# Result's moments and normalized rows taken straight from its banks, with T's first four tiles on two banks

**Profiler page.** The page is one execution under the profiler, slowest core; times in us unless marked ns, Lnnn a source line. Parts: engine busy times, 40 slices in busy tenths (PEclk is TensorE's granted clock), DMA queues, the critical chain, the costliest instruction groups (busy, mean ns, idle before and its releaser), DMA issues.

```text
span 1093.9 us, 25352 instructions
## 1 busy us (share of the span) xinstructions
PE 1079.5 (99%) x10090; PEld 906.4 (83%) x10090; DVE 722.7 (66%) x1364; ACT 537.7 (49%) x962; POOL 282.9 (26%) x249
## 2 busy tenths in 40 slices
PE   8999999999999999999999999999999999999997
PEld 6888788888888888888888888888888888888886
DVE  7685766766666575765757666575765757666545
ACT  4663563635446363563635546363463735546351
POOL 1533221231322213222232312213222222312200
PEclk9999999999999999999999999999999999999999
DMA  7000100100010000100100010000100001010000
GB/s 262 2 22 22 41 24 20 41 20 19 22 40 22 20 19 22 40 22 20 38 12 30 22 40 22 20 19 22 40 22 20 21 20 40 22 40 3 1 20 20
DMA packets 26860, 32.59 MB, mean 30 GB/s; under 512 B 4432, under 2 KB 23376, under 8 KB 26448
## 3 DMA queue, kind: packets, MB, share of 16 engines
q1 hardware_dynamic: 26400, 31.93, 8.9%
q10 hardware_dynamic: 432, 0.26, 0.1%
HBM read 23.80 MB, written 8.39 MB: 29 GB/s over the span
## 4 chain that ended last, share of the span: by engine, by line
PE 97%; DVE 2%; ACT 1%; issue 0%; DMA 0%; POOL 0%; DVEq 0%; POOLq 0%
PE bank L389 18%; PE bank L390 17%; PE bank L394 17%; PE bank L381 8%; PE bank L383 8%; PE bank L382 8%; PE bank L602 5%; PE bank L625 5%; PE bank L529 2%; PE bank L516 2%; PE bank L547 2%; PE bank L572 1%; PE bank L709 1%; PE bank L407 0%; PE bank L429 0%
## 5 line engine op out<-in xcount | busy, mean ns | idle before, releaser
L920 ACT ACTIVATE cat_hi<-bank 128x512 fp32r<-128x512 f32 x128 | 76.6, 598 | 128.9 <-PE bank L394 128.9
L1034 DVE SCALAR_TENSOR_TENSOR cat_lo<-bank,cat_hi 128x512 fp32r<-128x512 f32 x128 | 86.4, 685 | 40.9 <-ACT cat_hi L920 39.9
L885 ACT ACTIVATE T<-bank 128x512 f32<-128x512 f32 x128 | 75.6, 593 | 75.9 <-PE bank L394 75.9
L1034 DVE SCALAR_TENSOR_TENSOR U_lo<-bank,U_hi 128x512 fp32r<-128x512 f32 x128 | 78.0, 681 | 43.1 <-ACT U_hi L914 43.1
L389 PE MATMUL bank<-hT_hi,g_lo 128*128 128x512 f32 x256 | 102.8, 402 | 0.0
L383 PE MATMUL bank<-cat_hi,aw_hi 128*128 128x512 f32 (+1 forms) x272 | 102.6, 377 | 0.0
L382 PE MATMUL bank<-cat_hi,aw_lo 128*128 128x512 f32 (+1 forms) x272 | 102.6, 377 | 0.0
L381 PE MATMUL bank<-cat_lo,aw_hi 128*128 128x512 f32 (+1 forms) x272 | 102.6, 377 | 0.0
L1380 POOL TENSOR_TENSOR probs<-probs,den 128x512 f32<-128x512 f32 x64 | 67.0, 1058 | 132.8 <-DVE den L1125 132.8
L390 PE MATMUL bank<-U_hi,wt_hi 128*128 128x512 f32 x256 | 100.1, 391 | 0.0
L389 PE MATMUL bank<-U_hi,wt_lo 128*128 128x512 f32 x256 | 100.0, 390 | 0.0
(11 more groups left out here) (182 smaller groups left out, 2771.9 us busy)
## 6 DMA issues: line engine op xcount, KB each, us to landing
y<-in_x SPq DMA_DIRECT2D x16, 512.0 KB, 3.6
out<-res SPq DMA_DIRECT2D x15, 512.0 KB, 3.0
x_raw<-in_xT SPq DMA_DIRECT2D x14, 512.0 KB, 3.3
W_nat<-in_Wn SPq DMA_DIRECT2D x1, 1028.0 KB, 7.4
attn_nat<-in_attn SPq DMA_DIRECT2D x1, 1024.0 KB, 9.2
adjS_u<-in_adjS SPq DMA_DIRECT2D x32, 32.0 KB, 2.8
raw_A<-in_AwT SPq DMA_DIRECT2D x1, 1024.0 KB, 9.1
x_second<-in_xT SPq DMA_DIRECT2D x1, 512.0 KB, 10.5
```

The lines of the kernel that those rows point to most:

```text
L885: take(act.activation(T[:, n % DC, n // DC, :], bank[:], ACT.Copy), "B", f"T{n}", g)
L920: act.activation(cat_hi[:, n, :], bank[:], ACT.Relu).then_inc(cat_hi_ready, 1)
L1034: return dve.scalar_tensor_tensor(out=out, in0=bank, scalar=bias, in1=hi.bitcast(F32), op0=op, op1=ALU.subtract)
```

**Timings so far.**

| | us |
|---|---|
| median of 3 runs | 1097.38 |
| lowest and highest of them | 1095.69, 1097.69 |
| the profiled execution, its own time | 1095.9 |
| its span in the trace | 1093.9 |
| TensorE busy (matmul) | 1079.5 (99%) |
| VectorE busy | 722.7 (66%) |
| ScalarE busy | 537.7 (49%) |
| GpSimd busy | 282.9 (26%) |

**Computes.**

```python
def _layernorm(x, axis=-1, eps=1e-05):
    m = jnp.mean(x, axis=axis, keepdims=True)
    v = jnp.var(x, axis=axis, keepdims=True)
    return (x - m) / jnp.sqrt(v + eps)

# attention (_L0_gnn_ref): softmax(q k^T * SCALE + mask) v, projected by Wo
# graph layer (_L1_gnn_ref), h of shape (128, 64, 256), H = 4 heads:
Wh = jnp.einsum('bni,hoi->bhno', h, W) + bW[None, :, None, :]
e = jnp.einsum('bhno,hop->bhnp', Wh, attn)
scores = jnp.einsum('bhnp,bhmp->bhnm', e, Wh)
A_mat = jnp.tanh(jnp.where(adj[:, None, :, :], scores, 0.0))
hp = jax.nn.relu(jnp.einsum('bhnm,bhmo->bhno', A_mat, Wh))
cat = jnp.transpose(hp, (0, 2, 1, 3)).reshape(hp.shape[0], hp.shape[2], -1)
ha = cat @ A_w.T
hf = h @ fc_w.T
coeff = jax.nn.sigmoid(hf @ g1_w.T + ha @ g2_w.T + gbias)
# result of the layer: hf * coeff + ha * (1.0 - coeff)

x = _layernorm(x + _L0_gnn_ref(x, adj, adj, ...), axis=-1)
x = _layernorm(x + _L1_gnn_ref(x, adj, ...), axis=-1)
```

**Patch.** VectorE takes the moments of Result directly from banks R0 and R1 instead of from res. GpSimd forms one more row, from2 = -mean * rstd, with two operations. ScalarE no longer copies Result to res at the end of the turn; in the next turn, after its copy of T2, it writes the four normalized rows of 128x256 from the banks to res, as rstd * value + from2, and then gives both banks back. VectorE's four normalizing operations are gone. In the turn's table T2 and T3 stand on banks 4 and 5, where T0 and T1 were, and T4 and T5 on 6 and 7, which Result holds; the later tiles are moved along. In the last turn, where Result has banks 0 and 1, ScalarE's writes stand after T5.

```diff
-BODY = ("T0:4 score0:0 score1:1 score2:2 score3:3 T1:5 T2:6 T3:7 T4:4 T5:5 T6:6 T7:7 hf0:4 adj0:5 adj1:6 v0:0 v1:1 "
-        "probT0:2 probT1:3 probT2:0 probT3:1 U000:7 U001:4 U010:5 U011:6 U100:2 U101:3 U110:0 U111:1 attn0:7 attn1:4 "
-        "hf1:5 cat0:6 cat1:2 cat2:3 cat3:7 y0:0 y1:1 cat4:4 cat5:5 cat6:6 cat7:7 ha0:4 ha1:5 z0:6 z1:7 hT0:2 hT1:3 ")
+BODY = ("T0:4 score0:0 score1:1 score2:2 score3:3 T1:5 T2:4 T3:5 T4:6 T5:7 T6:4 T7:5 hf0:6 adj0:7 adj1:4 v0:0 v1:1 "
+        "probT0:2 probT1:3 probT2:0 probT3:1 U000:5 U001:6 U010:7 U011:4 U100:2 U101:3 U110:0 U111:1 attn0:5 attn1:6 "
+        "hf1:7 cat0:4 cat1:2 cat2:3 cat3:5 y0:0 y1:1 cat4:6 cat5:7 cat6:4 cat7:5 ha0:6 ha1:7 z0:4 z1:5 hT0:2 hT1:3 ")
 TURN = listed(BODY + "q0:0 q1:1 k0:2 k1:3 R0:6 R1:7")
...
             def res_out(g):
+
                 if later(g):
                     act.wait_ge(stored, g * 16)
                     carried(act)
+                act.wait_ge(from2_ready, g + 1)
+                carried(act)
+                for p in range(NP):
+                    bank = bank_of("B", f"R{p // 2}", g)
+                    ins = act.activation(res[:, p, :], bank[:, p % 2 * D:p % 2 * D + D], ACT.Identity,
+                                         bias=from2[:, p:p + 1], scale=rstd2[:, p:p + 1])
+                    ins.then_inc(out_ready, 1)
                 for q2 in range(2):
-                    bank = await_tile(act, "B", f"R{q2}", g)
-                    take(act.activation(res[:, 2 * q2:2 * q2 + 2, :], pairs_of(bank), ACT.Copy), "B", f"R{q2}", g)
+
+                    act.wait_ge(out_ready, g * NP + 2 * q2 + 2)
+                    act.sem_inc(taken[place_of("B", f"R{q2}", g)[0]], 1)
...
                 for n in range(KC):
                     T_out(B, n)
-                    if A is None and n == 3:
-                        res_out(B - 1)
                     if A is not None and n in EXP_AFTER:
                         exps(A, EXP_AFTER.index(n))
+                    if (n == 5 if A is None else n == 2) and later(B):
+                        res_out(B - 1)
...
                 if more:
                     queries(A + 1)
                     keys(A + 1)
-                    res_out(B)
...
             def result_moments(g):
-                for q2 in range(2):
-                    await_taken(dve, "B", f"R{q2}", g)
-                moments(g, res, stats2, mv2, stats2_ready, mv2_ready)
-
-            def result_normalized(g):
-                dve.wait_ge(rstd2_ready, g + 1)
                 for p in range(NP):
-                    dve.tensor_scalar(res[:, p, :], res[:, p, :], mv2[:, p, 0:1], rstd2[:, p:p + 1], ALU.subtract,
-                                      ALU.mult).then_inc(out_ready, 1)
+                    if p % 2 == 0:
+                        bank = await_tile(dve, "B", f"R{p // 2}", g)
+                    dve.bn_stats(stats2[:, p, :], bank[:, p % 2 * D:p % 2 * D + D]).then_inc(stats2_ready, 1)
+                dve.wait_ge(stats2_ready, g * NP + NP)
+                carried(dve)
+                for p in range(NP):
+                    dve.bn_aggr(mv2[:, p, :], stats2[:, p, :]).then_inc(mv2_ready, 1)
...
                 if A is not None:
                     shift(A, 0)
-                if later(B):
-                    result_normalized(B - 1)
                 if A is not None:
                     shift(A, 1)
...
                 pool.tensor_tensor(rstd2[:], rstd2[:], half[:], ALU.pow).then_inc(rstd2_ready, 1)
+                pool.tensor_scalar(from2[:], mv2[:, :, 0], -1.0, None, ALU.mult).then_inc(neg2, 1)
+                pool.wait_ge(rstd2_ready, g + 1)
+                pool.wait_ge(neg2, g + 1)
+                carried(pool)
+                pool.tensor_tensor(from2[:], from2[:], rstd2[:], ALU.mult).then_inc(from2_ready, 1)
```

More of the change, by code:

```diff
@@ L142, in stage_kernel @@
         mv1, mv2 = (sb(n, [P, NP, 2]) for n in ("mv1", "mv2"))
-        rstd1, rstd2, var1, from1 = (sb(n, [P, NP]) for n in ("rstd1", "rstd2", "var1", "from1"))
+        rstd1, rstd2, var1, from1, from2 = (sb(n, [P, NP]) for n in ("rstd1", "rstd2", "var1", "from1", "from2"))
         W_nat = at("W_nat", [P, DC * H2, D + 1], F32, r_cat)
@@ L199, in stage_kernel @@
         zeros_ready = sem("zeros_ready")
+        neg2, from2_ready = sem("neg2"), sem("from2_ready")
         def carried(eng):
```

**After the run.** Run time went up by 0.61%.

| | before | after |
|---|---|---|
| median of six runs, us | 1097.19 | 1102.91 |
| lowest and highest, us | 1095.69, 1097.69 | 1102.49, 1106.63 |
| span of the profiled execution, us | 1093.9 | 1101.4 |
| TensorE (matmul) busy, us | 1079.5 (99%) | 1083.3 (98%) |
| VectorE busy, us | 722.7 (66%) | 697.6 (63%) |

The ratio of after to before is 1.0061, with a 95% interval of 1.0051 to 1.0072: the kernel became slower by 5.7 us. The clock granted to TensorE is 0.998 in both profiles.

A forecast was written before the change was run, and what follows sets the result against it. The prediction took TensorE to bound the kernel: a 1.4 us wait of T4 in each of 14 turns, 14 x 1.4 = 19 us, on 1097 us gave 1116 us, 1.7% slower, range 1106 to 1122 us.

The forecast's parts named there:

- TensorE bounds the kernel, and only a new wait on TensorE counts: Whole kernel: TensorE holds 97% of the chain that ended last, so work taken from VectorE, ScalarE or GpSimd gains nothing.
- The moments and GpSimd's row are not the limit: Turn starting at 579.3: moments start about 1.1 us earlier, from2 is ready near 583.4; ScalarE's order is the limit.
- T4 waits in each of 14 turns: Where Result meets the next group's T: T4 starts near 588.0, a 1.4 us TensorE wait; T5 to T7 add none.
- Both banks are given back only after all four writes: ScalarE after T2's copy: increments stand behind the loop, so Result's banks come free when four writes end near 587.64.
- A release early enough to cost nothing: T4's bank: far faster writes or release ahead of 586.5 keep 1097 us; chance of the same time 0.06.
- The smaller terms: Before T4: T2's copy 585.41 to 586.01, writes 0.41 us each back to back, handover 0.2 us, first weight load 0.2 us.
- The last turn adds little: Last turn: Result has other banks there, so it adds little; no size given.

**Why the prediction missed: the wait was foreseen, its release was put two writes too late.**

The prediction was 1116 us with a range from 1106 to 1122 us, and 1102.91 us was measured, 0.6% slower than before instead of 1.7%.

The main cause of the slowdown is that T4, a tile of six matmuls early in each turn, now stands on the bank that Result holds, and TensorE waits for ScalarE's normalized writes to release it. TensorE's table of waits shows 14 new waits on the instruction that gives the bank back. T4 starts 0.44 us late in a turn and takes 0.13 us longer, 0.57 us x 14 = 8.0 us. With the writes moved one place up in ScalarE's list and all else kept, the wait was gone and the kernel took 1094.75 us, 8.2 us less.

Point by point:

- *TensorE bounds the kernel, and only a new wait on TensorE counts.* Right. VectorE's busy time fell by 25 us, from 722.7 to 697.6 us, and nothing of it came back: the kernel without the wait took 1094.75 us, and the kernel before with only the new table of banks 1094.96 us, although the first has the lighter VectorE.
- *The moments and GpSimd's row are not the limit.* Right in the 14 turns. The forecast had GpSimd's row ready 4.1 us after T0's first matmul (583.4 against 579.30); it was ready after 4.04 us (586.95 against 582.91), and the writes began only 2.6 us later, behind T2's copy.
- *T4 waits in each of 14 turns.* Right: 14 waits, none of them absorbed, and T5 to T7 followed without another, as forecast.
- *Both banks are given back only after all four writes.* This is the step that failed. The increments do stand behind the loop of writes in ScalarE's list, but the first of them, which gives back the bank that T4 wants, waits for a count of two completed writes; only the second waits for four. ScalarE's list had gone on past all four writes and handled the wait and the increment beside them: the increment ran at 590.6 us, before the fourth write started at 590.9, and T4 started 0.09 us after the end of the second write, 0.8 us before the fourth ended. With the increment's count raised from two to four, T4 started 0.10 us after the fourth write, and the kernel took 1116.0 us, the predicted time. In that kernel T4 is 0.44 + 0.91 = 1.35 us late, near the 1.4 us of the forecast; that the totals agree to the microsecond is partly luck, as the slower T4 and the last turn, which the sum did not have, stand against what the new table gives back, and the sum takes 14 x 1.4 = 19.6 us as 19. The predicted wait of 1.4 us was sized for a release that the code does not have; its size was 0.44 us, with 0.13 us for T4's slower run behind it.
- *A release early enough to cost nothing*, which the prediction named as the way to an unchanged time, did not come: the bank came back earlier than forecast, but still 0.44 us too late for T4. With the writes one place up it came in time.
- *The smaller terms* nearly cancelled each other. The first write started 0.50 us after the start of T2's copy, not 0.60, as the two overlap; the writes followed each other at 0.455 us, not 0.41, and the last one adds its whole 0.57 us; the handover with the weight load took 0.1 us, not 0.4.
- *The last turn adds little.* It adds one wait of 0.59 us, because the writes there stand ahead of the copies of T6 and T7, for which the adjacency products wait. There, and only there, the writes first wait 0.5 us for GpSimd's row.
- *Terms that the prediction did not have.* The new table shortens the step from the gathered products to the attention from 0.34 to 0.23 us in nearly every turn. So the trace's sum is 14 x 0.57 = 8.0 us, plus 0.6 us in the last turn, minus 13 x 0.11 = 1.4 us: 7.2 us, against 7.5 us between the two spans, of which about 0.5 us is already there in the first scores (13.68 us against 13.19). The medians differ by 5.7 us, as the profiled run of before was one of its shortest (1095.9 us against a median of 1097.19 us).

The Trainium skill's page Perfetto Trace Analysis, in its section on the DVE / Act Engine Instruction, has the sequencer free for the next instruction once one has been pushed into the wait queue, and its section Sequencer Loop has the sequencer start a control instruction itself. The trace agrees: the increment ran at 590.6 us and let T4 start at 590.63, inside the row of the four writes, which runs from 589.52 to 591.45.

**What to carry to other kernels.**

When a bank or buffer is released by a separate wait and increment, read the count that the wait names and date the release by the write that reaches it; its place in the engine's list only bounds it from below. When a change lengthens the time for which a buffer is held, put the start of the holder's last reader beside the time at which the next writer wants it: here writes that start 0.8 us earlier turned a loss of 5.7 us into none. Work taken from an engine that the bounding engine hardly waits for gains little or nothing: TensorE's table of waits names VectorE twice in the whole kernel (1.7 us), and 25 us less work on VectorE gained nothing that the medians show.

**What the runs showed of the hardware.**

- ScalarE handles a bare wait and increment while later writes are still running, and TensorE's first matmul follows the end of the awaited write by 0.09 to 0.10 us.
- A tile whose first weight load does not run ahead of its first matmul takes longer. T4 after the wait took 1.49 us to the next tile's start, against 1.36 us without it, and its first matmul 0.50 us against 0.39 us; its weight load started with that matmul at 590.63, while in the kernel before it started 0.23 us ahead (586.34, then 586.57). T1 in the kernel before, behind the scores and without a wait, shows the same: weight load and matmul both at 582.37, 0.50 us for the matmul, 1.48 us to T2. So a start that is 0.44 us late cost 0.57 us.
- A write of 128x256 from a bank with a bias and a scale per partition lasted 0.57 us, and in a row of four the writes started 0.455 us apart.
- Moving tiles among the banks shortened one step on TensorE, at which the profile shows no wait in either kernel in nearly every turn, from 0.34 to 0.23 us. What in it does so stays open.
